# An attention and expert layer on eight cores: the fourth rows of the score tiles filled by ScalarE and GpSimd, maxima split before their transposes and stored by quarters, a lag of 12 rounds in place of 20

## The chip, the cores and the metric

The kernel runs as one program on the 8 cores of one Trainium2 chip. Each core handles 2 of the 16 batches and needs nothing of the other cores. The metric is the device time in microseconds of the slowest core; the median over runs is given, less is better. Engine names are those of the profile: PE is TensorE, with its weight loads as PEld; DVE is VectorE, ACT ScalarE, POOL GpSimd, SP SyncE, which here only issues DMAs.

## What is computed

```python
def reference(x, txt, ...):                       # x (16, 256, 64, 2), txt (16, 128, 256)
    h = tok(x)                                    # 2 Re sum_n C_n B_n exp(log_dA_n * l): (16, 256, 256)
    h = concatenate([h, txt], axis=1)             # (16, 384, 256)
    h = h + attn(layernorm(h))                    # 16 heads of 16, positions, softmax, layer norm of x + out
    h = h + ffn(layernorm(h))                     # 2 shared and 16 routed experts, top 4 by softmax
    return h

# inside attn, for a batch and a head:
logits = einsum('bhqd,bhkd->bhqk', Q, K) / scale * scale_matrix
attn = softmax(logits, axis=-1)
out = einsum('bhqk,bhkd->bhqd', attn, V) * (1.0 + yellow * eps_adaptive)
```

## The kernel before, in words

A first block (up to about 69.4 us of the profiled execution) computes the 256 image tokens from their states and splits weights into a high part, rounded to the fast 32-bit matmul type (fp32r), and a low part, the rest. Most products are made of three matmuls, high by high, high by low and low by high (`mm3`, lines 1038 to 1042).

The second block does everything else. Its order is one list of steps, `ORDER` (lines 160 to 165); every engine walks through the whole list and does its own share of each step, so the place of a step in the list sets its place in every engine's queue. Semaphores tie the engines together. `attention()` (line 116) makes the middle part of the list, `experts()` the end, and `after_attention(b)` the steps from the output projection to the gates.

Attention of one batch has 24 rounds: 8 pairs of heads by 3 tiles of 128 tokens. Each round is done twice. An "s" round (line 1160) computes the scores of 128 queries against 384 keys for the two heads of a pair, with two matmuls of 64 rows, and VectorE takes their negated maxima over the keys (`m_neg`, line 924). A transposed round, "st" (line 1175), computes keys against queries with the maxima already subtracted, ScalarE takes the exponentials (`probs`, line 763), and "av" (line 1101) multiplies them by the values, once for two "st" rounds. `LAG = 20` puts "st" 20 rounds behind "s"; the loop in `attention()` emits for each two rounds: st, st, s, s, av. So there are (2 x 24 + 20) / 2 = 34 such twos (I call them pairs of rounds): the first ten have no "st", the last ten no "s". Besides, `put` scatters the other steps over the same list: batch 1's projections from position 0, low parts of the expert weights ("w", on GpSimd, 18 pieces), the head copies and divisions ("oc", "o", "div") after each third pair, and `after_attention(0)`.

The score tile `QK[b]` is [128, 8 pairs, 2 sides, 384]. Of each four rows, three hold Q and K rows in high and low parts, stored by five DMAs from SP per half of the pairs (`store_rows`, line 630, steps "k"). The fourth row holds ones on the K side at four places, zeros elsewhere on both sides, and on the Q side at the places with ones the negated maxima, so that the transposed product subtracts them. Before: a tile `pad` is loaded and rounded in the first block (lines 324, 343), and the steps "pad" write all fourth rows of each batch by a DMA of 768 KB from SP (line 665).

Maxima, before: `PARTS = 2`, so after each 12 rounds the step "mT" (line 1167) transposes the maxima of half the pairs to 8 rows of the PSUM bank `side`; "mh" (line 751) has ScalarE copy them as the high part, followed by a one-column exponential `exp_ahead`; "ml" (line 927) has VectorE take the low part; and SP stores each with its own DMA (lines 679 to 684). The first "st" of a half waits for both stores (line 1177).

PSUM: a ring of three places (`ROUND = 3`, `places()`, line 174) is shared by "s", "st", the projections and most other products; each use waits until the use three places earlier has been read. The bank `side` is shared by "mT", "o" and keep-warm matmuls, and the bank `av_ps` belongs to "av".

Of the kernel before, what the change touches and what calls it, by code (L numbers as in the profile page):

```python
# [51 lines left out]
COPIES, HI_ROW, LO_ROW = 4, 3, 7  # L52
# [5 lines left out]
PARTS = 2  # L58
# [53 lines left out]
LAG = 20  # L112
# [3 lines left out]
def attention():  # L116

    turned = [("st", n, b) for b in range(BATCH) for n in range(ROUNDS)]
    weighed = [("av", k, b) for b in range(BATCH) for k in range(STEPS)]
    aside = [[] for _ in range(SPAN + 8)]  # L120

    def put(first, every, work):
        for n, step in enumerate(work):
            aside[int(first + every * n)] += [step]

    put(0, 1, steps("xT0 xT1 q0 k0 q1 k1 v bo hb", 1))
    put(1, 1.5, numbered("up_high", UP_PIECES, 0))
    put(11, 1.5, numbered("w", 2 * UP_PIECES, 0)[UP_PIECES:] + numbered("w", UP_PIECES, 0))
    for b in range(BATCH):
        for h in range(PARTS):  # L130
            at = QUARTER * (2 * b + h + 1)
            put(at, 1, [("mT", h, b), ("mh", h, b), ("ml", h, b)])
        for g in range(STEPS // NT):
            at = LAG + ROUNDS * b + 2 * NT * (g + 1) + 1
            put(at, 1, [("oc", g, b), ("o", g, b), ("div", g, b)])
    put(LAG + ROUNDS + 4, 1.5, after_attention(0))

    out = []
    for two in range((SPAN + 8) // 2):
        s_left, st_left = [2 * two, 2 * two + 1], [2 * two - LAG, 2 * two + 1 - LAG]  # L140
        for what in "ttssA":
            if what == "s":
                b, n = divmod(s_left.pop(0), ROUNDS)
                if b < BATCH:
                    out += [("s", n, b)]
            elif what == "t":
                turn = st_left.pop(0)
                if 0 <= turn < 2 * ROUNDS:
                    out += [turned[turn]]
            else:  # L150
                k = two - LAG // 2 - 1
                if 0 <= k < 2 * STEPS:
                    out += [weighed[k]]
            if len(s_left) == 1 and what == "s":
                out += aside[2 * two]
        out += aside[2 * two + 1]
    return out


ORDER = steps("pad", 0) + steps("pad", 1) + warm(8) + steps("ln1 pos xT0 xT1", 0) + warm(4) + steps("ln1", 1)  # L160
ORDER += steps("q0 k0 q1 k1 wl v", 0) + steps("pos", 1) + steps("bo hb", 0)
# [32 lines left out]
def fusion_kernel(nc, ssm, c_ri, log_dt, txt, rby, qk_bias, rows, freq, w_up, w_down, w_small, ident_c, pad_c, out):  # L194
# [4 lines left out]
    with ctx:  # L199
# [26 lines left out]
        with ExitStack() as placing:  # L226
            pad = sb("pad", [P // COPIES, 2 * TOK], f32r, placing)[:, :]
            pad_raw = sb("pad_raw", [P // COPIES, 2 * TOK], f32, placing)[:, :]
# [27 lines left out]
        pad_loaded = sem("pad_loaded")  # L256
# [12 lines left out]
        with tok:  # L269
# [45 lines left out]
            with nc.Block() as block:  # L315
                @block.sync
                def _(sp):
# [6 lines left out]
                    sp.dma_start(pad_raw, pad_c).then_inc(pad_loaded, 16)  # L324
# [8 lines left out]
                def _(act):  # L333
# [8 lines left out]

                    act.wait_ge(pad_loaded, 16)
                    act.activation(pad, pad_raw, ACT.Copy)
# [226 lines left out]
        max_h, max_l = ([sb(f"max_{part}{h}", [2 * PART, TOK], f32r)[:, :] for h in range(PARTS)] for part in "hl")  # L571
# [6 lines left out]
        m_neg = [sb(f"m_neg{b}", [P, NT, PARTS, 2, PART]) for b in range(BATCH)]  # L578
# [16 lines left out]
        pad_in, rows_in = [sem(f"pad_in{b}") for b in range(BATCH)], [sem(f"rows_in{m}") for m in range(KT)]  # L595
# [39 lines left out]
        def store_maxima(queue, b, h, row, src):  # L635

            queue.dma_start(QK[b][row:P:P // 2, PART * h:PART * h + PART, QSIDE, :].bitcast(f32),
                            src[h].bitcast(f32)).then_inc(max_stored[h], 16)
# [13 lines left out]
        with nc.Block() as block:  # L652
            @block.sync
            def _(sp):
# [8 lines left out]
                for what, n, b in ORDER:  # L663
                    if what == "pad":
                        sp.dma_start(QK[b][HI_ROW:P:COPIES, :, :, :].rearrange("p a s n -> p a (s n)").bitcast(f32),
                                     pad.bitcast(f32).unsqueeze(1).to_broadcast([P // COPIES, PAIRS, 2 * TOK])) \
                            .then_inc(pad_in[b], 16)
                    elif what == "k":

                        half(sp, "q", n, b)  # L670
# [8 lines left out]
                    elif what == "mT":  # L679

                        half(sp, "mT", n, b)
                        store_maxima(sp, b, n, HI_ROW, max_h)
                        drained(sp, "mT", n, b)
                        store_maxima(sp, b, n, LO_ROW, max_l)
# [17 lines left out]
            def _(act):  # L702
# [28 lines left out]
                for what, n, b in ORDER:  # L731
# [12 lines left out]
                    elif what in ("q", "k"):  # L744
                        full(act, what, n, b)
                        if b:
# [37 lines left out]
            def _(dve):  # L784
# [108 lines left out]
                for what, n, b in ORDER:  # L893
# [28 lines left out]
                    elif what == "s":  # L922
                        full(dve, what, n, b)
                        read(dve.tensor_reduce(m_neg[b][:, n % NT, n // NT // PART, :, n // NT % PART],  # L924
                                               psum(what, n, b).rearrange("p (e n) -> p e n", e=2)[:, :, 0:TOK],
                                               AX.X, ALU.max, negate=True), what, n, b, 2)
# [51 lines left out]
            def _(pool):  # L978
# [14 lines left out]
                for what, n, b in ORDER:  # L993
                    if what == "ln1":
# [4 lines left out]
                        pool.memset(v_aug[b][:, :, :, DK:DK + 1], 1.0).then_inc(vinit, 1)  # L999
                    elif what == "wl":  # L1000
# [27 lines left out]
            def _(pe):  # L1028
# [102 lines left out]
                for at, (what, n, b) in enumerate(ORDER):  # L1131
# [95 lines left out]
def _constants():  # L1227

    p = np.arange(P)
    pad = np.zeros((P // COPIES, 2, TOK), np.float32)  # L1230
    pad[[0, 1, P // 8, P // 8 + 1], KSIDE] = 1.0
    turns = (P * np.arange(NT)[None, :, None] + p[:, None, None]) / (2.0 * np.pi * 10000.0 ** (np.arange(0, D, 2) / D * 2.0))
    return {"freq": turns.astype(np.float32),
            "ident_c": np.eye(P, dtype=np.float32), "pad_c": pad.reshape(P // COPIES, 2 * TOK)}
# [51 lines left out]
```

## Time and profile before

| what | us |
|---|---|
| median of 3 runs | 281.45 |
| runs | 279.91 to 282.35 |
| the profiled execution's own time | 279.54 |
| its span, slowest core (core 7) | 277.3 |
| spans of the eight cores | 274.3 to 277.3 |
| busy, PE | 184.1 (66%) |
| busy, DVE | 179.1 (65%) |
| busy, ACT | 118.6 (43%) |
| busy, POOL | 84.2 (30%) |

A span runs from a core's first to its last instruction; the own time also has what lies around it. Busy times are averages over stages with different limits. The row by stage, "PEclk", is the TensorE clock that was granted, as a share of 2.4 GHz; 0.50 is 1.2 GHz.

### The profile page before, as it was taken

Reading aid. Unit: us, or ns where it says so; the run is one execution under the profiler, and the core shown is the slowest. Engines: PE = TensorE matmul, PEld = TensorE weight load, DVE = VectorE, ACT = ScalarE, POOL = GpSimd, SP = SyncE. Lnnn points to the kernel's source line nnn. Section 1 sums busy time; section 2 is a strip of 40 time slices with the busy share of each in tenths; the row PEclk is TensorE's granted clock in tenths of the full one; section 3 lists DMA queues with packets and bytes.
Section 4 is the critical chain, followed back from the end, with each engine's and each line's share of the span. In section 5 each row is a group of like instructions: output and inputs, shape, how many; then the busy total and the mean of one; then the engine's idle time right before and its main releaser. Section 6 shows DMA issues by size and latency. Waiting matters only on the chain.

```text
span 277.3 us, 4478 instructions; the slowest of 8 cores (274.3 to 277.3 us)
## 1 busy us (share of the span) xinstructions
PE 184.1 (66%) x1670; PEld 140.2 (51%) x1670; DVE 179.1 (65%) x412; ACT 118.6 (43%) x187; POOL 84.2 (30%) x86
## 2 busy tenths in 40 slices
PE   0000001341884985798988785869998997999994
PEld 0000001341582762333433432439997996999993
DVE  4999999999777478867888485413487324422221
ACT  5200299001131262256676476745244472434440
POOL 5000000000383999700000011004367233454452
PEclk9999999999997597559999999998999999999999
DMA  5899200000787080000000000004233000733101
GB/s 109 225 329 344 80 0 0 2 5 2 101 195 272 28 308 8 3 1 6 0 5 2 2 4 0 0 30 148 61 113 94 20 2 4 228 115 113 59 1 57
DMA packets 8757, 21.32 MB, mean 77 GB/s; under 512 B 1184, under 2 KB 4992, under 8 KB 8352
## 3 DMA queue, kind: packets, MB, share of 16 engines
q1 hardware_dynamic: 8224, 20.48, 23.9%
q10 hardware_dynamic: 512, 0.56, 1.5%
q8 instruction: 13, 0.21, 0.3%
q14 instruction: 8, 0.07, 0.1%
HBM read 13.82 MB, written 0.84 MB: 53 GB/s over the span
## 4 chain that ended last, share of the span: by engine, by line
PE 50%; DVE 13%; issue 6%; ACT 4%; POOL 1%; DVEq 0%; ACTq 0%
PE ring L1040 8%; PE ring L1041 7%; PE ring L1042 7%; PE ring L1097 6%; DVE m_neg L924 6%; PE av_ps L1112 5%; PE side L1040 2%; PE av_ps L1041 2%; PE av_ps L1042 2%; PE side L1042 2%; PE av_ps L1040 2%; PE side L1041 2%; ACT probs L763 2%; DVE stats L792 1%; PE ring L1048 1%
## 5 line engine op out<-in xcount | busy, mean ns | idle before, releaser
L989 POOL TENSOR_TENSOR act_l<-gated,act_h 128x384 fp32r<-128x384 f32 x36 | 38.2, 1062 | 60.7 <-ACT act_h L720 60.6
L924 DVE TENSOR_REDUCE m_neg<-ring 128x2 f32<-128x768 f32 x48 | 44.6, 952 | 10.5 <-PE ring L1097 10.3
L812 DVE TENSOR_TENSOR gated<-gated,gates 128x384 f32<-128x384 f32 x32 | 19.3, 602 | 47.3 <-ACT gated L709 40.4
L1097 PE MATMUL ring<-QK 64*128 64x384 f32 x192 | 38.2, 460 | 12.3 <-issue 4.2
L763 ACT ACTIVATE probs<-ring 128x768 f32<-128x768 f32 x48 | 36.5, 817 | 21.8 <-PE ring L1097 18.4
L547 PE MATMUL kps<-ZR,GR 128*32 128x32 f32 x256 | 7.3, 242 | 57.4 <-DVE mark L518 57.4
L1097 PEld LDWEIGHTS ring<-QK 64*128 64x128 f32 x192 | 18.5, 211 | 38.5 <-issue 14.4
L547 PEld LDWEIGHTS kps<-ZR,GR 128*32 128x32 f32 x256 | 6.8, 155 | 57.8 <-issue 47.7
L1040 PE MATMUL ring<-dn_h,act_h 128*128 128x256 f32 x108 | 30.6, 283 | 0.0
L1041 PE MATMUL ring<-dn_l,act_h 128*128 128x256 f32 x108 | 30.4, 281 | 0.0
L1042 PE MATMUL ring<-dn_h,act_l 128*128 128x256 f32 x108 | 30.2, 280 | 0.0
L1112 PE MATMUL av_ps<-probs,v_aug 128*32 128x384 f32 x192 | 21.4, 518 | 1.0 <-ACT probs L763 1.0
L1040 PEld LDWEIGHTS ring<-dn_h,act_h 128*128 128x128 f32 x108 | 20.3, 188 | 0.2 <-issue 0.2
L1042 PEld LDWEIGHTS ring<-dn_h,act_l 128*128 128x128 f32 x108 | 20.4, 189 | 0.0
L1041 PEld LDWEIGHTS ring<-dn_l,act_h 128*128 128x128 f32 x108 | 20.3, 188 | 0.0
L720 ACT ACTIVATE act_h<-gated 128x384 fp32r<-128x384 f32 x36 | 18.7, 518 | 0.2 <-DVE gated L812 0.2
L709 ACT ACTIVATE gated<-side 128x384 f32<-128x384 f32 x18 | 8.9, 492 | 22.6 <-PE side L1042 22.6
L709 ACT ACTIVATE gated<-av_ps 128x384 f32<-128x384 f32 x18 | 8.9, 492 | 22.1 <-PE av_ps L1042 22.0
L982 POOL TENSOR_TENSOR veps<-mv,eps_attn 128x3 f32<-128x3 f32 x2 | 0.4, 192 | 48.0 <-DVE mv L796 48.0
L1040 PE MATMUL side<-hT_h,up_h 128*128 128x384 f32 x36 | 12.6, 349 | 1.2 <-issue 1.2
L996 POOL MEMSET v_aug<- 128x768 f32 x2 | 1.5, 742 | 37.7 <-DVE eps_attn L891 37.7
L1040 PE MATMUL av_ps<-hT_h,up_h 128*128 128x384 f32 x36 | 12.6, 350 | 0.0
(191 smaller groups left out, 439.6 us busy)
## 6 DMA issues: line engine op xcount, KB each, us to landing
gates<-gate_dram SPq DMA_DIRECT2D x16, 384.0 KB, 3.6
up_raw<-in_w_up SPq DMA_DIRECT2D x1, 2304.0 KB, 17.9
dn_raw<-in_w_down SPq DMA_DIRECT2D x1, 2304.0 KB, 23.1
QK<-pad SPq DMA_DIRECT2D x2, 768.0 KB, 11.6
QK<-qk_h SPq DMA_DIRECT2D x8, 192.0 KB, 2.9
QK<-qk_h SPq DMA_DIRECT2D x4, 384.0 KB, 3.0
QK<-qk_l SPq DMA_DIRECT2D x8, 192.0 KB, 2.9
ws_raw<-in_w_small SPq DMA_DIRECT2D x1, 1040.0 KB, 11.1
```

Source lines behind the costliest of these rows:

```text
L547: ins = pe.matmul(to, left[:, c].rearrange("p a b -> p (a b)"), right[:, c].rearrange("p h w -> p (h w)"), start=left is GR, stop=left is GI)
L709: act.activation(gated[:, u % 3, :], up_ps[u % 2][:, 0:TOK], ACT.Gelu).then_inc(gelu_done, 1)
L720: act.activation(act_h[:, u % 3, :], gated[:, u % 3, :], ACT.Copy).then_inc(hi_done, 1)
L763: read(act.activation(probs[:, r % NP], psum(what, n, b).rearrange("p (e n) -> p e n", e=2)[:, :, 0:TOK], ACT.Exp), what, n, b, 2)
L812: dve.tensor_tensor(gated[:, u % 3, :], gated[:, u % 3, :], gates[at % GATE_RING][:, q % 2, :], ALU.mult) \
L924: read(dve.tensor_reduce(m_neg[b][:, n % NT, n // NT // PART, :, n // NT % PART], psum(what, n, b).rearrange("p (e n) -> p e n", e=2)[:, : ...
L989: pool.tensor_tensor(act_l[:, u % 3, :], gated[:, u % 3, :], act_h[:, u % 3, :].bitcast(f32), ALU.subtract).then_inc(lo_done, 1)
L1040: pe.matmul(to, a[0], w[0], start=first, stop=False, **more)
L1041: pe.matmul(to, a[0], w[1], start=False, stop=False, **more)
L1042: return pe.matmul(to, a[1], w[0], start=False, stop=last, **more)
L1097: ins = pe.matmul(psum(what, n, b)[:, e * BANK:e * BANK + TOK], left[rows_e], right[rows_e, p, :], start=True, stop=True)
L1112: ins = pe.matmul(av_ps[32 * j:32 * j + 32, 0:TOK], v_aug[b][:, i, 4 * g + j, :], probs[:, (r + j // 2) % NP, j % 2, :], start=i == 0, sto ...
```

## The change

The fourth rows are no longer written by a DMA. Step "zero" has ScalarE set the whole Q side of half the pairs to zero on 128 partitions, step "one" has GpSimd set the K side to one; SP's row stores wait for both. As the zero rows of the Q side meet any value of the K side harmlessly, ones need not be placed singly. The maxima are split into a high and a low part on 128 partitions, before the transposes (step "ms", VectorE), by quarters (`PARTS = 4`); one transpose group gives high and low rows together, one ScalarE copy brings them to SBUF, one DMA stores them. The table load of the exponential gets its own step "exp". `LAG` becomes 12. Batch 1's xT steps move ahead of the first "s" round, its v, and bo and hb of both batches, to later positions; batch 1's pos moves between k0 and q1 of batch 0. The order of the steps is otherwise made by the same functions, which now give 30 pairs of rounds, six of them "s" alone and six "st" alone.

```diff
-COPIES, HI_ROW, LO_ROW = 4, 3, 7
+COPIES, MAX_ROW, MAX_APART = 4, 3, 32
-PARTS = 2
+PARTS = 4
 PART = PAIRS // PARTS
 QUARTER = ROUNDS // PARTS
-LAG = 20
+LAG = 12
...
-    put(0, 1, steps("xT0 xT1 q0 k0 q1 k1 v bo hb", 1))
+    put(0, 1, steps("zero0 zero1", 1))
+    put(1, 2, steps("q0 k0 q1 k1", 1))
+    put(15, 1, steps("v", 1))
+    put(12, 1, steps("bo hb", 0) + steps("bo hb", 1))
...
         for h in range(PARTS):
-            at = QUARTER * (2 * b + h + 1)
-            put(at, 1, [("mT", h, b), ("mh", h, b), ("ml", h, b)])
+            at = QUARTER * (PARTS * b + h + 1)
+            put(at - 1, 1, [("ms", h, b), ("mT", h, b), ("mh", h, b)])
...
-ORDER = steps("pad", 0) + steps("pad", 1) + warm(8) + steps("ln1 pos xT0 xT1", 0) + warm(4) + steps("ln1", 1)
-ORDER += steps("q0 k0 q1 k1 wl v", 0) + steps("pos", 1) + steps("bo hb", 0)
+ORDER = steps("zero0 zero1 one0", 0) + warm(8) + steps("ln1", 0) + steps("one1", 0)
+ORDER += steps("pos xT0 xT1", 0) + warm(4) + steps("ln1", 1)
+ORDER += steps("q0 k0", 0) + steps("pos", 1) + steps("q1 k1 exp wl", 0) + steps("one0 one1", 1)
+ORDER += steps("v", 0) + steps("xT0 xT1", 1)
 ORDER += attention() + steps("gates", 0)
...
-                    sp.dma_start(pad_raw, pad_c).then_inc(pad_loaded, 16)
...
-                    act.wait_ge(pad_loaded, 16)
-                    act.activation(pad, pad_raw, ACT.Copy)
...
-        def store_maxima(queue, b, h, row, src):
+        def store_maxima(queue, b, h):
-            queue.dma_start(QK[b][row:P:P // 2, PART * h:PART * h + PART, QSIDE, :].bitcast(f32),
-                            src[h].bitcast(f32)).then_inc(max_stored[h], 16)
+            queue.dma_start(QK[b][MAX_ROW:P:MAX_APART, PART * h:PART * h + PART, QSIDE, :].bitcast(f32),
+                            max_rows[h % 2].bitcast(f32)).then_inc(max_stored[h], 16)
+
+        def pairs_of(b, m, side):
+            return QK[b][:, m * PAIRS // KT:(m + 1) * PAIRS // KT, side, :]
...
-                    if what == "pad":
-                        sp.dma_start(QK[b][HI_ROW:P:COPIES, :, :, :].rearrange("p a s n -> p a (s n)").bitcast(f32),
-                                     pad.bitcast(f32).unsqueeze(1).to_broadcast([P // COPIES, PAIRS, 2 * TOK])) \
-                            .then_inc(pad_in[b], 16)
-                    elif what == "k":
+                    if what == "k":
+                        sp.wait_ge(q_zero, b * KT + n + 1)
+                        sp.wait_ge(k_one, b * KT + n + 1)
...
                     elif what == "mT":
-                        half(sp, "mT", n, b)
-                        store_maxima(sp, b, n, HI_ROW, max_h)
                         drained(sp, "mT", n, b)
-                        store_maxima(sp, b, n, LO_ROW, max_l)
+                        store_maxima(sp, b, n)
...
+                    elif what == "zero":
+                        zeros = ident[:, 0:1].unsqueeze(2).to_broadcast([P, PAIRS // KT, TOK])
+                        act.activation(pairs_of(b, n, QSIDE), zeros, ACT.Copy, scale=0.0).then_inc(q_zero, 1)
+                    elif what == "exp":
+                        act.activation(exp_ahead[:, :], minus_half[:, 0:1], ACT.Exp)
                     elif what == "mh":
                         full(act, "mT", n, b)
-                        if b:
-                            act.wait_ge(max_stored[n], 32 * b)
-                        read(act.activation(max_h[n], psum("mT", n, b)[0:2 * PART, 0:TOK], ACT.Copy),
-                             "mT", n, b)
-                        act.activation(exp_ahead[:, :], minus_half[:, 0:1], ACT.Exp)
+                        if n >= 2:
+                            act.wait_ge(max_stored[n - 2], 16 * (b + 1))
+                        elif b:
+                            act.wait_ge(max_stored[PARTS - 2 + n], 16 * b)
+                        read(act.activation(max_rows[n % 2], psum("mT", n, b)[0:4 * PART, 0:TOK], ACT.Copy),
+                             "mT", n, b, 2)
...
-                    elif what == "ml":
-                        half(dve, "mT", n, b)
-                        read(dve.tensor_tensor(max_l[n], psum("mT", n, b)[0:2 * PART, 0:TOK],
-                                               max_h[n].bitcast(f32), ALU.subtract), "mT", n, b)
+                    elif what == "ms":
+                        for r in range(NT * PART * (n + 1) - ROUND, NT * PART * (n + 1)):
+                            drained(dve, "s", r, b)
+                        high, lower = (m_split[b][:, n, :, :, part] for part in range(2))
+                        dve.tensor_copy(high.bitcast(f32r), m_neg[b][:, n]).then_inc(max_high, 1)
+                        dve.wait_ge(max_high, b * PARTS + n + 1)
+                        dve.tensor_tensor(lower, m_neg[b][:, n], high, ALU.subtract).then_inc(max_low, 1)
...
+                    elif what == "one":
+                        pool.memset(pairs_of(b, n, KSIDE).bitcast(f32), 1.0).then_inc(k_one, 1)
...
                     elif what == "mT":
                         free(what, n, b)
-                        for r in range(NT * PART * (n + 1) - ROUND, NT * PART * (n + 1)):
-                            drained(pe, "s", r, b)
+                        pe.wait_ge(max_low, b * PARTS + n + 1)
                         for i in range(NT):
-                            ins = pe.transpose(psum(what, n, b)[0:2 * PART, i * P:(i + 1) * P],
-                                               m_neg[b][:, i, n].rearrange("p e q -> p (e q)"), ident[:, :])
+                            ins = pe.transpose(psum(what, n, b)[0:4 * PART, i * P:(i + 1) * P],
+                                               m_split[b][:, n, i].rearrange("p e h q -> p (e h q)"), ident[:, :])
...
                         if n % (NT * PART) == 0:
-                            pe.wait_ge(max_stored[n // (NT * PART)], 32 * (b + 1))
+                            pe.wait_ge(max_stored[n // (NT * PART)], 16 * (b + 1))
```

`m_neg` is laid out by quarters first, and `m_split` (high and low side by side) and two `max_rows` tiles of 8 rows take the place of `max_h` and `max_l`.

## Rows read from the trace of the kernel before

**Rows 1.** Windows of core 7: length, each engine's busy us (count), PEclk, DMA share, GB/s.
```profile
86.67:114.77 28.10, 22.25 (x91) 14.21 (x92) 21.02 (x29) 9.97 (x18) 25.31 (x22) 0.69 0.30 114
114.77:153.64 38.87, 34.31 (x234) 14.44 (x234) 30.18 (x44) 23.87 (x36) 1.01 (x1) 0.87 0.01 3
153.64:166.39 12.75, 10.22 (x90) 5.68 (x90) 7.86 (x26) 8.02 (x13) 1.10 (x2) 1.00 0.01 3
166.39:185.71 19.32, 13.00 (x106) 5.60 (x99) 7.99 (x41) 12.68 (x21) 1.05 (x2) 1.00 0.01 5
...
104.00:107.80 3.80, 1.60 (x8) 0.59 (x8) 3.80 (x5) 0.00 (x0) 3.80 (x4) 0.97 0.04 13
107.80:114.77 6.97, 4.80 (x17) 2.24 (x18) 6.16 (x9) 1.97 (x3) 6.97 (x7) 0.50 0.01 4
...
120.00:124.70 4.70, 4.70 (x29) 1.72 (x27) 3.12 (x4) 2.10 (x5) 0.00 (x0) 0.51 0.01 2
```

**Rows 2.** Chain of waits ahead of the first score round: start, length, what.
```profile
82.49 4.18 issue
86.67 0.44 PE ring L1097 x2
```

**Rows 3.** Timeline of SP's DMA issues: start, length, line, target<-source, count.
```profile
69.40 1.40 SPq L665 DMA_DIRECT2D QK<-pad  x2
77.85 4.71 SPq L633 DMA_DIRECT2D QK<-qk_h  x3
82.60 1.54 SPq L633 DMA_DIRECT2D QK<-qk_l  x2
...
101.54 1.25 SPq L633 DMA_DIRECT2D QK<-qk_l  x2
...
112.06 0.55 SPq L637 DMA_DIRECT2D QK<-max_l  x1
```

**Rows 4.** Timeline of GpSimd; in brackets its idle time before and what ended it.
```profile
69.68 0.74 POOL L996 MEMSET v_aug<- 128x768 f32 x1 [37.72 <-DVE eps_attn L891]
71.04 0.19 POOL L982 TENSOR_TENSOR veps<-mv,eps_ln 128x3 f32<-128x3 f32 x1 [0.62 <-DVE mv L796]
...
104.71 11.07 POOL L252 TENSOR_TENSOR up_l<-up_raw,up_h 128x512 fp32r<-128x512 f32 x9
```

**Rows 5.** Timeline of ScalarE.
```profile
34.14 1.94 ACT L352 ACTIVATE ws_h<-ws_raw 128x2080 fp32r<-128x2080 f32 x1
...
79.35 0.58 ACT L749 ACTIVATE qk_h<-ring,qkb 128x384 fp32r<-128x384 f32 x1 [0.47 <-PE ring L1042]
```

**Rows 6.** Timeline of VectorE.
```profile
78.18 1.35 DVE L910 SCALAR_TENSOR_TENSOR qk_l<-ring,qkb,qk_h 128x384 fp32r<-128x384 f32 x2
...
103.68 5.27 DVE L924 TENSOR_REDUCE m_neg<-ring 128x2 f32<-128x768 f32 x6
...
111.50 0.53 DVE L929 TENSOR_TENSOR max_l<-side,max_h 8x384 fp32r<-8x384 f32 x1
...
177.30 0.21 DVE L861 TENSOR_TENSOR pr<-l_exp,l_sum 128x48 f32<-128x48 f32 x1
```

**Rows 7.** Two lines of the kernel: durations in ns, min/median/max, first and last start.
```profile
L829 DVE SCALAR_TENSOR_TENSOR xn<-xn,rstd,pe_tab x6: 472/483/1166, 72.3 to 85.5; 128x256 f32<-128x256 f32 x6
...
L876 DVE SCALAR_TENSOR_TENSOR xa<-xn,mv,row_b x6: 473/480/1271, 163.2 to 202.7; 128x256 f32<-128x256 f32 x6
```

**Rows 8.** Chain of waits in the middle of the attention: start, length, what.
```profile
130.87 0.82 ACT probs L763
131.74 0.44 PE ring L1097 x2
132.18 0.78 PE av_ps L1112 x8
132.96 0.39 PE ring L1097 x2
133.42 0.82 ACT probs L763
...
139.12 0.49 PE side L1172 x3
```

More of the change, by code:

```diff
@@ L191, with fusion_kernel @@
 PLACE, PLACE_USES = places()
-def fusion_kernel(nc, ssm, c_ri, log_dt, txt, rby, qk_bias, rows, freq, w_up, w_down, w_small, ident_c, pad_c, out):
+def fusion_kernel(nc, ssm, c_ri, log_dt, txt, rby, qk_bias, rows, freq, w_up, w_down, w_small, ident_c, out):
     f32, f32r, i32 = mybir.dt.float32, mybir.dt.float32r, mybir.dt.int32
@@ L225, in fusion_kernel @@
         row_b = sb("row_b", [P, 4, D])
-        with ExitStack() as placing:
-            pad = sb("pad", [P // COPIES, 2 * TOK], f32r, placing)[:, :]
-            pad_raw = sb("pad_raw", [P // COPIES, 2 * TOK], f32, placing)[:, :]
         xa = [sb(f"xa{b}", [P, NT, D]) for b in range(BATCH)]
@@ L255, in fusion_kernel @@
         dt_in, ssm_in, bc_in, rby_in, cst_in = (sem(n) for n in ("dt_in", "ssm_in", "bc_in", "rby_in", "cst_in"))
-        pad_loaded = sem("pad_loaded")
         small_in, large_in, text_in = sem("small_in"), sem("large_in"), sem("text_in")
@@ L569, in fusion_kernel @@
         v_aug = [sb(f"v_aug{b}", [P, NT, HEADS, 32]) for b in range(BATCH)]
-        max_h, max_l = ([sb(f"max_{part}{h}", [2 * PART, TOK], f32r)[:, :] for h in range(PARTS)] for part in "hl")
+        max_rows = [sb(f"max_rows{h}", [4 * PART, TOK], f32r)[:, :] for h in range(2)]
         l_t, gate_t = sb("l_t", [EXPERTS, TOK])[:, :], sb("gate_t", [EXPERTS, TOK])[:, :]
@@ L577, in fusion_kernel @@
         veps, rstd = sb("veps", [P, NT]), sb("rstd", [P, NT])
-        m_neg = [sb(f"m_neg{b}", [P, NT, PARTS, 2, PART]) for b in range(BATCH)]
+        m_neg = [sb(f"m_neg{b}", [P, PARTS, NT, 2, PART]) for b in range(BATCH)]
+        m_split = [sb(f"m_split{b}", [P, PARTS, NT, 2, 2, PART]) for b in range(BATCH)]
         o_rec = sb("o_rec", [P, NT * 4])
@@ L594, in fusion_kernel @@
         centred, h2_normal = sem("centred"), sem("h2_normal")
-        pad_in, rows_in = [sem(f"pad_in{b}") for b in range(BATCH)], [sem(f"rows_in{m}") for m in range(KT)]
+        q_zero, k_one = sem("q_zero"), sem("k_one")
+        rows_in = [sem(f"rows_in{m}") for m in range(KT)]
+        max_high, max_low = sem("max_high"), sem("max_low")
         max_stored = [sem(f"max_stored{h}") for h in range(PARTS)]
@@ L923, in _ @@
                         full(dve, what, n, b)
-                        read(dve.tensor_reduce(m_neg[b][:, n % NT, n // NT // PART, :, n // NT % PART],
+                        read(dve.tensor_reduce(m_neg[b][:, n // NT // PART, n % NT, :, n // NT % PART],
                                                psum(what, n, b).rearrange("p (e n) -> p e n", e=2)[:, :, 0:TOK],
                                                AX.X, ALU.max, negate=True), what, n, b, 2)
-                    elif what == "ml":
-                        half(dve, "mT", n, b)
-                        read(dve.tensor_tensor(max_l[n], psum("mT", n, b)[0:2 * PART, 0:TOK],
-                                               max_h[n].bitcast(f32), ALU.subtract), "mT", n, b)
+                    elif what == "ms":
[5 more added lines that the diff above has]
+                        dve.tensor_tensor(lower, m_neg[b][:, n], high, ALU.subtract).then_inc(max_low, 1)
                     elif what == "div":
@@ L1161, in _ @@
                         p, i = n // NT, n % NT
-                        if n == 0:
-                            pe.wait_ge(pad_in[b], 16)
                         if p % (PAIRS // KT) == 0 and i == 0:
@@ L1229, in _constants @@
     p = np.arange(P)
-    pad = np.zeros((P // COPIES, 2, TOK), np.float32)
-    pad[[0, 1, P // 8, P // 8 + 1], KSIDE] = 1.0
     turns = (P * np.arange(NT)[None, :, None] + p[:, None, None]) / (2.0 * np.pi * 10000.0 ** (np.arange(0, D, 2) / D * 2.0))
     return {"freq": turns.astype(np.float32),
-            "ident_c": np.eye(P, dtype=np.float32), "pad_c": pad.reshape(P // COPIES, 2 * TOK)}
+            "ident_c": np.eye(P, dtype=np.float32)}
 def kernel(x, txt, L0_tok_log_dt, L0_tok_inv_A_real, L0_tok_A_imag, L0_tok_B_ri, L0_attn_rby, L0_attn_Wq, L0_attn_bq,
```

## The prediction

> **What bounds the kernel now.** I read the mean clock and span of each core first (all eight within 1.1%, clocks 0.94 to 0.95, so no die is apart), then the busy time by stages [rows 1], the chain of waits [rows 2, 8], and the queues one by one [rows 3 to 6]. The reader is to see four stages in [rows 1] between the first score round (86.67) and the experts (185.71), 99.0 us in all; what lies before 69.4 and the 91.6 us after 185.71 is not touched. From 86.67 to 114.77 only "s" rounds run, ten pairs of them, between batch 1's projections. From 114.77 to 153.64, 14 pairs run with "s", "st" and "av" together. From 153.64, ten pairs of "st" run without "s" while batch 0's after-attention chain passes; it splits at 166.39, where VectorE starts ln_stats of batch 0. No engine is full everywhere: VectorE and GpSimd lead in the first stage, TensorE and the loop through its three ring places in the second, latency in the last.
>
> In the middle stage the chain repeats [rows 8]: an exponential 0.82, two score matmuls 0.44, av 0.78, two score matmuls 0.39, and the next exponential starts 2.55 us after the first (130.87 to 133.42). VectorE's two maxima need 1.8 of that [rows 6].
>
> **The change, part by part.** The sum is made on the profiled execution (span 277.3, own time 279.54); the median shown is 281.45, 0.7% more. The schedule has 34 pairs of rounds before (2x24 rounds + lag 20, halved) and 30 after: six of "s" alone, 18 together, six of "st" alone. Four "s"-only and four "st"-only pairs become four combined ones.
>
> Term 1, start of the scores. TensorE idles 4.18 us before 86.67 [rows 2], until the fifth row store of pairs 0 to 3 lands. Those five issues take from 77.85 to 84.14 [rows 3], although their operands were there by 79.5 (the low parts of q0 and k0 end then [rows 6]); behind two pad transfers of 768 KB issued at 69.40 they crawl, while two of batch 1, with the queue free, take 1.25 [rows 3]. Without pads: about 0.6 each from the same start. Against this, POOL now has a 1536-element fill (the v_aug fill took 0.74 for 768 [rows 4], so 1.4) ahead of the fill and of the root that ln1's result waits for; it had 0.62 us of idle there [rows 4], so all is 0.7 later. ScalarE's two zero fills have 1536 elements each; 2080 took 1.94 [rows 5], so 1.45 each from 69.4 to 72.4, under ln1 and before its first transpose at 74.2: free. If that cover went it would cost up to 2.9. Rows stored: first issue 78.6, fifth issue at 81.4, landing 2.9 later: 84.3. Beside it, the moved pos of batch 1 sits between the low parts of k0 and q1 on VectorE, and v and batch 1's transposes are now ahead of s0, in what was idle time; v's add ends near 84.3 by that queue. s0 at 84.9, so -1.8 (from -2.7 to 0 if the POOL work stretches it). SP now waits for both fills before the stores; they are done by 75.
>
> A row that speaks against the change: pos's three VectorE instructions on two SBUF operands took 0.48 each as a rule, but one took 1.17, and L876's longest took 1.27 against 0.48 [rows 7]; in both cases a GpSimd operation was running. The new pair "ms" (a copy and a subtraction of 128x12, both from SBUF) runs for quarters 0 to 2 while GpSimd works through its 18 back-to-back pieces of 1.25 us [rows 4]; the old max_l read PSUM and took 0.53 [rows 6] beside the same pieces.
> The Trainium skill (SBUF — State Buffer, Who interferes with whom) says that a VectorE instruction with two SBUF inputs contends with a GpSimd instruction that reads SBUF, and that the loser blocks for the whole instruction. By that rule the subtraction of each ms waits until the running piece ends; the trace agrees, with 1.17 against 0.48. If nothing were held back the sum below would be 2.2 us lower.
> I take 0.45 for ms alone (0.21 and a wait, twice [rows 6]) and 1.95 beside GpSimd: each of its two instructions held back 0.75, as the two long cases were (1.17 and 1.27 against 0.48). Its bounds are 0.45 and 2.95 (each waiting for a whole piece).
>
> Term 2, from s0 to st0: 28.1 us before. After, VectorE has 12 maxima at 0.88 (5.27 for six [rows 6]), four low parts at 0.55 (one of 384 elements took 0.53 there), one ms: 0.45 until the first matmuls are through, then 13.2. But st0 waits for quarter 0 of the maxima: 0.45 + 6x0.88 + 3x0.55 + 0.5 (q0 waits for ScalarE, which has batch 1's zero fills, 2.9, ahead of it) = 7.9; ms 0.45; its transposes 0.5 [rows 8]; s7 0.44; then k1's six matmuls, 1.05 (the spacing of ScalarE's reads [rows 5]), which stand ahead of mh in ScalarE's queue with k1's copy 0.58 and one up_high 0.55 (512 elements, by the rate of the 2080); mh 0.48: 12.0. The store needs 2.7 from issue to the waiting matmul (112.06 to 114.77 [rows 1, 3]): 14.7. Now the maximum of a quarter needs one store after one copy, no low part behind VectorE's queue. With GpSimd in the way of ms, +1.5: 16.2. The removed max_h/max_l pair and its exp_ahead are counted in that. st0 at 101.1. Queued behind mT's store on SP are only k1's five row stores, wanted 12 rounds later; bo and hb pass behind GpSimd's pieces, and are wanted only by wo. Bounds of this term: 14.2 if ms is free and every copy quick; 20.3 if the clock is at 1.2 GHz all through: two scores and a projection, 0.88 + 1.05 at 2.4 GHz, become twice that at most, 3.9, where VectorE needs 2.3, so up to 1.0 more on each of four such pairs once its waits are taken off.
>
> Term 3, 14 combined pairs: 38.9 before. After: 14x2.56 = 35.8. v of batch 1 now falls in it: twice the columns of q, so 2.1, partly at the low clock: 2.5. Quarters: five transposes with copies, 0.25 each (an estimate: TensorE's 0.49 [rows 8], half of it in the gaps of the loop), and 0.4 twice where the copy of the heads stands ahead of mh in ScalarE's gap: 2.05. ms2 beside GpSimd, half hidden in VectorE's slack: 0.7. The clock: it fell to 1.2 GHz at 107.8 after TensorE was busy 1.60 of 3.80 us, and came back at 124.7 after 4.70 us of 4.70 busy [rows 1]. Before st0 TensorE is now again mostly idle, so st0 starts at the low level; with st, s and av together at once it is full, and I charge two pairs at 3.3, +1.5. Sum 42.6: 143.7. Bounds 38 to 46.
>
> Term 4, four combined pairs with the after-attention chain: 12.75 before for four "st"-only ones. Eight maxima join. VectorE's queue: 7.9 busy as before, eight maxima 7.0, two ms 0.9, together 15.8; it waits for ScalarE's copy of oT 0.8, for wo's matmuls 1.1 and about 1 for the ring: 18.7. Bounds: 15.8 and 12.75 + 7.0 + 0.9 = 20.7. This is where the merged rounds are paid back: VectorE had been 40% idle there.
>
> Term 5, from ln_stats to the experts: the same instructions in the same order, plus mT3's transpose under the wait for the root: 19.3.
>
> Sum: 84.9 + 16.2 + 42.6 + 18.7 + 19.3 = 181.7 against 185.71, -4.0. 279.54 - 4.0 = 275.5; times 281.45/279.54, 277.4 us.
>
> **Rivals.** (a) More is gained: GpSimd does not hold ms back and the clock stays up (-2.2, -1.5), so 271.8, on the median 273.6. For: L829's median is 0.48 beside one long case [rows 7]; against: GpSimd's pieces are without a gap [rows 4].
> (b) Nothing is gained: the first stage runs mostly at 1.2 GHz (+2.8 of the 4.1 that its bound allows) and term 4 takes its upper end (+2.0): -4.0 becomes +0.8, 282. In between lie many mixtures, centre 281. For: the clock was 0.69 over the first stage [rows 1].
> (c) Slower, by one mechanism: the clock stays at 1.2 GHz for the combined stage. A pair at that level took about 3.4 (38.9 less eleven pairs at 2.59 leaves 10.4 for the first three), 0.9 more than 2.56. The forecast carries two such pairs; it is used up when 4.0/0.9 = 4.4 more stay low, and if all 14 do, the cost is 12x0.9 + 1.7 for v: +8.5, 288. For: the level lasted 17 us, from 107.8 to 124.7, and the mean of the whole stage was 0.87 [rows 1]. Against: av was missing then, and the level rose within 4.7 us of full work.
> (d) The change does not do what it says: the fills land on a path (both +2.9 at the start). The queues at 69.4 to 74 leave no room for more than the 0.7 counted; 2 in 100, inside (b).
>
> **How the numbers follow.** Forecast 0.45, (a) 0.2, (b) 0.23, (c) 0.12. The forecast's own range is 275 to 280. For 8 in 10 I take 271.5 (a with a shorter term 4) to 282.0 (the upper half of b) and leave c out. More than 1% is about what a measurement of this kernel can tell: faster than 278.6 holds 0.38 of the forecast, all of (a) and a little of (b), 0.61; within it 0.28; slower than 284.3 is (c), 0.11.
>
> **What would show it.** No idle of 4 us ahead of the first score matmul, and it near 85; five row stores issued in about 3 us; st0 near 101, released by the max_rows store; the pairs at 2.55 once the clock is back; ms subtractions of about 1.3 us in quarters 0 to 2 and 0.2 later; ln_stats 18 to 19 us after the first of the last four combined pairs starts; 19.3 from there to the experts. The forecast fails if TensorE's clock is at 1.2 GHz beyond the third combined pair, if st0 comes after 104, or if the four pairs of term 4 take under 16.

## The result: 292.1 us, slower, and the profile after

Measured: 292.06 us, median of 4 runs (291.54 to 292.25), against 281.9 (279.91 to 282.75) for the kernel before on the same chip. The ratio is 1.0385, 95% interval 1.0338 to 1.0433: 3.9% slower. The forecast was 277.4 with a range up to 282.0; the measured time lies above it, and above every rival's time too. The profiled execution after has core spans from 283.9 to 289.4 us; before they were 274.3 to 277.3. Medians here are over all runs; the ratios leave out runs in which a die ran at a lower clock, or that lie over 1.5% above the fastest of their kernel.

The page of the slowest core (core 1) has one group that the page before could not have. The columns are line, engine, operation, names, shapes, count, then busy us and mean ns, then the idle time before.

```profile
L936 DVE CAST m_split<-m_neg 128x12 fp32r<-128x12 f32 x8 | 15.5, 1940 | 0.9
```

A product of 48 elements a row took 0.21 us before [rows 6], so 1940 ns for a copy of 12 stands out, and the mean may hide something. The view of that line gives minimum, median and maximum:

```profile
L936 DVE CAST m_split<-m_neg x8: 174/174/14301, 94.8 to 178.1; 128x12 fp32r<-128x12 f32 x8
```

One of eight took 14.3 us. VectorE's timeline on core 1 (start, length, then what) shows which: the high part of quarter 0.

```profile
92.11 1.81 DVE L929 TENSOR_REDUCE m_neg<-ring 128x2 f32<-128x768 f32 x2
94.23 0.62 DVE L915 SCALAR_TENSOR_TENSOR qk_l<-ring,qkb,qk_h 128x384 fp32r<-128x384 f32 x1 [0.30 <-ACT qk_h L748]
94.76 14.30 DVE L936 CAST m_split<-m_neg 128x12 fp32r<-128x12 f32 x1
109.09 0.17 DVE L938 TENSOR_TENSOR m_split<-m_neg,m_split 128x12 f32<-128x12 f32 x1
```

GpSimd's timeline of the same stretch ends a run without a gap at the same moment (104.10 + 4.93 = 109.03):

```profile
94.49 1.67 POOL L1020 TENSOR_TENSOR h<-image,row_b 128x256 f32<-128x256 f32 x2
96.10 0.74 POOL L1020 TENSOR_TENSOR h<-text,row_b 128x256 f32<-128x256 f32 x1
96.78 7.37 POOL L254 TENSOR_TENSOR dn_l<-dn_raw,dn_h 128x512 fp32r<-128x512 f32 x6
104.10 4.93 POOL L254 TENSOR_TENSOR up_l<-up_raw,up_h 128x512 fp32r<-128x512 f32 x4
114.25 6.36 POOL L254 TENSOR_TENSOR up_l<-up_raw,up_h 128x512 fp32r<-128x512 f32 x5 [5.22 <-ACT up_h L739]
```

It ended only because it ran dry: the next piece needs an `up_h` of ScalarE, which stands in ScalarE's queue behind k1's copy, which waits for TensorE, which waits for the split maxima. TensorE's timeline, then ScalarE's:

```profile
93.50 0.44 PE L1107 MATMUL ring<-QK 64*128 64x384 f32 x2
109.41 0.80 PE L1179 MATMUL side<-ident,m_split 128*8 128x128 f32 x3 [15.47 <-DVE m_split L938]
...
113.08 0.58 ACT L748 ACTIVATE qk_h<-ring,qkb 128x384 fp32r<-128x384 f32 x1 [18.37 <-PE ring L1052]
113.56 0.62 ACT L739 ACTIVATE up_h<-up_raw 128x512 fp32r<-128x512 f32 x1
```

Each core has exactly one such copy. On cores 1 and 3 it is quarter 0 (14.30 and 14.31 us). On the other six it is quarter 1, 10.42 to 12.75 us, with quarter 0 at 0.21 to 0.61. Core 0 as their example, VectorE's timeline:

```profile
94.10 0.21 DVE L936 CAST m_split<-m_neg 128x12 fp32r<-128x12 f32 x1
94.35 0.77 DVE L938 TENSOR_TENSOR m_split<-m_neg,m_split 128x12 f32<-128x12 f32 x1
103.12 11.85 DVE L936 CAST m_split<-m_neg 128x12 fp32r<-128x12 f32 x1
115.00 0.17 DVE L938 TENSOR_TENSOR m_split<-m_neg,m_split 128x12 f32<-128x12 f32 x1
```

The steps of the forecast, read at four starts on the slowest core: the first exponential of "st" at 117.25 (the forecast's st0, 101.1, plus the 0.8 from matmul to exponential before, is 101.9), the copy of `oT` at 161.87 (146.0: the 143.7 of the sum plus the 2.3 from 153.64 to that copy before), ln_stats at 178.38 (162.4), the table load ahead of the first expert at 196.61 (179.9, before's 183.91 less 4.0). The lateness is 15.3, 15.9, 16.0 and 16.7: all but 1.4 us of it is there at the first exponential. On core 0 that exponential is in time, at 102.24, and the 12.5 us are lost in the combined stage.

The first maximum's start, 85.67 to 86.90, against 86.94 to 87.72 before, and the 16.3 to 16.5 us from the `oT` copy to ln_stats (forecast 16.4) agree. So the question is one instruction.

### The profile page after: what moved, and what is told of

Same layout as the page of the kernel before. It is cut to its first block and busy times, and to the rows that moved or that the text cites. A ratio compares the mean times of both kernels' runs of the same rounds, so it can differ in the third digit from the quotient of the medians.

```text
span 289.4 us, 4540 instructions; the slowest of 8 cores (283.9 to 289.4 us)
## 1 busy us (share of the span) xinstructions
PE 187.2 (65%) x1682; PEld 142.0 (49%) x1682; DVE 195.4 (68%) x424; ACT 125.3 (43%) x191; POOL 89.2 (31%) x90
## 5 line engine op out<-in xcount | busy, mean ns | idle before, releaser
L817 DVE TENSOR_TENSOR gated<-gated,gates 128x384 f32<-128x384 f32 x32 | 20.0, 629 | 46.0 <-ACT gated L708 37.8
L1107 PE MATMUL ring<-QK 64*128 64x384 f32 x192 | 36.9, 451 | 7.6 <-DVE m_neg L929 3.0
L1107 PEld LDWEIGHTS ring<-QK 64*128 64x128 f32 x192 | 18.2, 207 | 32.8 <-issue 10.4
L1122 PE MATMUL av_ps<-probs,v_aug 128*32 128x384 f32 x192 | 22.5, 544 | 0.8 <-ACT probs L768 0.8
L1009 POOL MEMSET QK<- 128x1536 f32 x4 | 5.5, 1384 | 37.7 <-DVE eps_attn L896 37.7
L1179 PE MATMUL side<-ident,m_split 128*8 128x128 f32 x24 | 4.8, 320 | 17.8 <-DVE m_split L938 17.7
L936 DVE CAST m_split<-m_neg 128x12 fp32r<-128x12 f32 x8 | 15.5, 1940 | 0.9
```

The source lines that it names most:

```text
L817: dve.tensor_tensor(gated[:, u % 3, :], gated[:, u % 3, :], gates[at % GATE_RING][:, q % 2, :], ALU.mult) \
L936: dve.tensor_copy(high.bitcast(f32r), m_neg[b][:, n]).then_inc(max_high, 1)
L1107: ins = pe.matmul(psum(what, n, b)[:, e * BANK:e * BANK + TOK], left[rows_e], right[rows_e, p, :], start=True, stop=True)
L1122: ins = pe.matmul(av_ps[32 * j:32 * j + 32, 0:TOK], v_aug[b][:, i, 4 * g + j, :], probs[:, (r + j // 2) % NP, j % 2, :], start=i == 0, sto ...
```

## Experiments

The forecast held that `ms` waits for one GpSimd piece at most; I call that W. The first four runs were set up for three theories. A: a copy is shut out as long as GpSimd has another piece ready, while an instruction with two SBUF inputs waits for one piece only. B: the trace books on the copy a wait for something else. C: without the stall another wait takes its place. Theory D came after them: while GpSimd works without a gap, any VectorE instruction with two SBUF inputs, or a copy from SBUF, is shut out until the run ends. Each ratio below is to the kernel before on the same chip, with its 95% interval.

**e1_two_inputs.** Is it the cast as a form?

```diff
-dve.tensor_copy(high.bitcast(f32r), m_neg[b][:, n]).then_inc(max_high, 1)
+dve.tensor_tensor(high.bitcast(f32r), m_neg[b][:, n], m_neg[b][:, n], ALU.max).then_inc(max_high, 1)
```

> The copy of ms becomes a tensor_tensor (maximum of m_neg with itself) that writes the same values: one instruction with two SBUF inputs in place of a cast. Theory A (the cast is shut out as long as GpSimd has another piece ready; an instruction with two SBUF inputs waits for one piece only): no m_split instruction over 1.3 us on any core, ms of quarters 0 and 1 about 1.5 to 2.5 us together, time about 278 us (277 to 281), 0.985 of before. Theory B (the long cast is only where the trace books a wait for something else, an earlier maximum or TensorE): the first ms stays at 10 to 14 us, time 292. Theory C (the stall goes, but another wait takes most of its place, the max store or GpSimd's late pieces): no long m_split, time 286 to 290.

Measured 291.73 us, ratio 1.0367 (1.0312 to 1.0423). The form with two inputs is shut out likewise; VectorE's timeline of core 3:

```profile
94.90 14.29 DVE L936 TENSOR_TENSOR m_split<-m_neg 128x12 fp32r<-128x12 f32 x1
109.22 0.17 DVE L938 TENSOR_TENSOR m_split<-m_neg,m_split 128x12 f32<-128x12 f32 x1
```

A wait for one piece, W, is ruled out for either form, and with it the half of A that spared two inputs. B had the time right, 292, and still stands.

**e2_scalar_cast.** ScalarE makes the high part, VectorE only subtracts.

```diff
+elif what == "ms":
...
+    act.activation(m_split[b][:, n, :, :, 0].bitcast(f32r), m_neg[b][:, n],
+                   ACT.Copy).then_inc(max_high, 1)
...
-dve.tensor_copy(high.bitcast(f32r), m_neg[b][:, n]).then_inc(max_high, 1)
```

> The high part of ms is made by ScalarE, and VectorE keeps the subtraction. Theory A: the ScalarE copy takes 0.2 us, the subtraction at most 1.3; the hand-over between two engines costs about 0.2 each time and ScalarE's queue can hold it back in the combined pairs: 277 to 282 us. Theory B: 292, as the wait moves with the step. Theory C: 286 to 290.

Measured 291.35 us, ratio 1.0346 (1.0277 to 1.0414): A's 277 to 282 is missed, B's 292 met. The hand-over from ScalarE to VectorE, put at 0.2 in the expectation, is 0.02 to 0.04 us. The wait moves to the instruction that is left, 12.5 to 14.6 us on seven cores; core 4, and core 0, which escaped and has a span of 273.4 us:

```profile
94.20 14.60 DVE L940 TENSOR_TENSOR m_split<-m_neg,m_split 128x12 f32<-128x12 f32 x1
...
94.14 0.17 DVE L940 TENSOR_TENSOR m_split<-m_neg,m_split 128x12 f32<-128x12 f32 x1
101.65 1.10 DVE L940 TENSOR_TENSOR m_split<-m_neg,m_split 128x12 f32<-128x12 f32 x1 [0.36 <-ACT m_split L758]
```

**e3_gap.** The change as it is, but GpSimd waits for its own previous piece before each of the 18, so that a gap opens and nothing else changes.

```diff
+past = n - UP_PIECES if n >= UP_PIECES else n + UP_PIECES
+if past:
+    pool.wait_ge(large_split, past)
```

> The cast stays; GpSimd waits ahead of each of its 18 pieces for the end of the piece before, which leaves a gap between two pieces that back-to-back issue does not. Theory A: the cast gets in at the next gap, so no cast over 1.4 us once the pieces run (one beside bo or hb, which have no gap, may still wait for two or three of their instructions, up to 3); the pieces take about 0.1 us more each; time 277 to 282. A variant of A, that the cast is shut out for as long as any piece is left, gap or not: the long cast stays at 10 to 14 us, 292. Theory B: 292 too, with the long instruction unchanged.

Measured 280.44 us, ratio 0.9949 (0.9913 to 0.9986): of 292.06 us, 11.6 come back for a wait that costs GpSimd about 0.1 a piece (8.03 for six against 7.37). What is left of the long copies, 3.2 to 3.7 us on six cores, lies where bo, hb and the first of those pieces still run without a gap; core 0, VectorE, then GpSimd, whose second piece of the gapped six starts at about 97.8:

```profile
94.06 3.73 DVE L936 CAST m_split<-m_neg 128x12 fp32r<-128x12 f32 x1
106.63 0.63 DVE L936 CAST m_split<-m_neg 128x12 fp32r<-128x12 f32 x1
...
96.50 8.03 POOL L254 TENSOR_TENSOR dn_l<-dn_raw,dn_h 128x512 fp32r<-128x512 f32 x6
```

This is the decisive run: the length of GpSimd's run decides, not that of the piece. B and the variant of A, which both kept 292, fall with it.

**e4_fills.** Is it GpSimd's reading of SBUF? The 18 low parts become fills.

```diff
-low_part(pool, flat, piece * WPIECE, (piece + 1) * WPIECE).then_inc(large_split, 1)
+pool.memset(flat[1][:, piece * WPIECE:(piece + 1) * WPIECE].bitcast(f32), 0.0).then_inc(large_split, 1)
```

> The cast stays; the 18 low parts of the expert weights are left out of the computation: GpSimd fills them with zeros instead, same tiles, same count, back to back. Theory A, with the fills' shorter run (about 0.5 us each, 9 us in all against 22): the cast still waits until the run ends, but the run ends earlier, so a cast of 0 to 6 us; if fills let the cast in, none over 0.6. Time 276 to 284. Theory B: 292.

Measured 281.48 us, ratio 1.0013 (0.998 to 1.0045). The copy of quarter 0 takes 4.3 to 4.9 us, to the end of a run that is now shorter (97.34 + 1.91 = 99.25); core 0:

```profile
94.80 4.48 DVE L936 CAST m_split<-m_neg 128x12 fp32r<-128x12 f32 x1
...
94.54 2.84 POOL L1027 MEMSET dn_l<- 128x512 f32 x6
97.34 1.91 POOL L1027 MEMSET up_l<- 128x512 f32 x4
104.46 0.53 POOL L1027 MEMSET up_l<- 128x512 f32 x1 [5.21 <-ACT up_h L739]
```

Fills that read nothing shut the copy out as well. For an instruction with two SBUF inputs that is not shown, and the trace of the change speaks against it: beside GpSimd's new fills two of pos's instructions took 0.47 each, as alone. Core 1 after, VectorE, then GpSimd:

```profile
82.48 0.87 DVE L834 SCALAR_TENSOR_TENSOR xn<-xn,rstd,pe_tab 128x256 f32<-128x256 f32 x2
...
82.22 2.71 POOL L1009 MEMSET QK<- 128x1536 f32 x2
```

**e5_gap_late.** e3, and the bo and hb of batch 0 wait for the first `ms`, so that no run is there at quarter 0.

```diff
 elif what == "bo":
     full(pool, "xT", KT - 1, b)
+    if b == 0:
+        pool.wait_ge(max_low, 1)
```

> The gaps ahead of GpSimd's 18 pieces as in e3, and bo and hb of both batches, which have none, wait for quarter 0's ms. Theory D (any VectorE instruction with two SBUF inputs or a cast from SBUF is shut out until GpSimd's back-to-back run ends; a gap ends a run): the cast of quarter 0, 3.2 to 3.7 us in e3 on most cores, takes 0.2; quarters 1 and 2 stay at 0.2 to 1.3; spans fall by up to 3.5 us against e3, time 277 to 278, 0.985 of before: the forecast's size. Theory E (what is left between e3 and the forecast is not the cast but the clock and the combined pairs): less than 1 us below e3, 280.

Measured 281.24 us, ratio 0.9922 (0.9877 to 0.9966). The stall is gone as D said: no copy or subtraction of quarters 0 to 2 is over 1.25 us, quarter 0 takes 0.17 and 0.17, and the first exponential is at 100.6 to 103.2. The time is not D's. Of twelve runs four are 277.2 to 278.2, seven 281.1 to 281.7 and one 291.6; the ratio counts the four and three of the seven, and over all runs the median is within 0.2% of that of the kernel before (281.60). The 0.985 was not reached, and a gain on e3 is not shown. As E had it, the rest lies in the combined pairs and the clock: from the first exponential to the `oT` copy cores 0 and 5 need 50.5 us at a mean clock of 0.80, the others 45.7 to 47.5 at 0.87 to 0.91, and the forecast had 44.1. From 118 to 130 core 0 has a mean clock of 0.58, core 3 of 1.00 (columns as in [rows 1]):

```profile
118.00:130.00 12.00, 11.12 (x57) 4.70 (x57) 7.59 (x14) 5.20 (x8) 8.04 (x7) 0.58 0.01 3
```

```profile
118.00:130.00 12.00, 10.29 (x79) 4.57 (x79) 10.21 (x20) 8.15 (x13) 7.10 (x6) 1.00 0.02 4
```

**e6_probe.** The kernel before, plus one VectorE instruction of 128x12 on SBUF operands, beside the 18 pieces.

```diff
+elif what == "probe":
+    dve.wait_ge(probe_set, 1)
+    dve.tensor_tensor(probe[:, 1, :], probe[:, 0, :], probe[:, 0, :], ALU.max)
```

> The kernel before with one VectorE instruction added, a tensor_tensor of 128x12 with two SBUF inputs, behind the tenth score round of batch 0, while GpSimd's 18 pieces run back to back (93.5 to 115.8). Theory D: the one instruction takes 8 to 10 us, until GpSimd's last piece ends near 115.8, all maxima behind it wait, and the time rises by 7 to 10 us, to 289 to 292, 1.03 of before. Theory F (the starvation needs something else of the change, the shorter lag or the fills): it takes at most 1.3 us and the time is that of before within 0.5%.

Measured 289.25 us, ratio 1.0292 (1.0241 to 1.0344), by one instruction that nobody waits for but VectorE's own queue. It took 0.59 to 1.05 us on cores 0, 1, 2, 6 and 7, and 10.22, 10.91 and 10.24 on cores 3, 4 and 5, whose spans are 285.4 to 286.6 against 274.9 to 277.1. Core 4, VectorE and GpSimd, then VectorE on core 0:

```profile
104.60 10.91 DVE L933 TENSOR_TENSOR probe<-probe 128x12 f32<-128x12 f32 x1
...
94.53 9.97 POOL L253 TENSOR_TENSOR dn_l<-dn_raw,dn_h 128x512 fp32r<-128x512 f32 x8
104.46 11.03 POOL L253 TENSOR_TENSOR up_l<-up_raw,up_h 128x512 fp32r<-128x512 f32 x9
...
104.86 0.92 DVE L933 TENSOR_TENSOR probe<-probe 128x12 f32<-128x12 f32 x1
110.94 0.54 DVE L936 TENSOR_TENSOR max_l<-side,max_h 8x384 fp32r<-8x384 f32 x1
```

The same instruction, started 0.3 us apart, takes 0.92 or 10.91; nothing between was seen in this run. So F falls, and D's 8 to 10 us are there on three cores of eight: whether such an instruction is shut out differs from core to core. The old `max_l`, which reads PSUM, takes 0.54 beside the same run.

**e7_fills_alone.** The kernel before with the fills in place of the pads; lag 20 and the old maxima stay.

```diff
-ORDER = steps("pad", 0) + steps("pad", 1) + warm(8) + ...
+ORDER = steps("zero0 zero1 one0", 0) + warm(8) + ...
```

> The kernel before with the fourth rows filled by ScalarE and GpSimd in place of the two pad transfers, all else as before (lag 20, two halves, max_h and max_l; batch 1's transposes behind s0). By my term 1: the row stores are issued in about 3 us, the first score round starts 1.5 to 2.5 us earlier than 86.67; 279 to 280 us, 0.993 of before; if the shorter idle time also keeps TensorE's clock up from 87 to 97, up to 3 us more. Rival: the first round comes earlier but the stage is bound by VectorE and the max stores, so nothing is left by st0: same as before.

Measured 282.07 us, ratio 1.0023 (0.9994 to 1.0051). Term 1 is there: the first score round at 83.8 to 85.0, against 86.3 to 87.0 before. But it buys nothing, and 279 to 280 is missed. Batch 1's pos stands behind v, as before. GpSimd's gapless run beside it, now with the fills in it, lasts to 89.0 to 89.6, where it ended at 85.3 to 86.3, and pos's three instructions take 3.4 to 4.1 us in place of 2.3 to 2.4. So the first maximum starts at 87.7 to 89.0 (before 86.9 to 87.7) and the first exponential of "st" at 115.6 to 118.5 (113.9 to 116.4). That this is the cause was read, not tested. Core 0, VectorE, then GpSimd:

```profile
84.28 1.09 DVE L923 TENSOR_TENSOR v_aug<-ring,row_b 128x256 f32<-128x256 f32 x3 [0.87 <-PE ring L1050]
85.28 3.73 DVE L835 SCALAR_TENSOR_TENSOR xn<-xn,rstd,pe_tab 128x256 f32<-128x256 f32 x3
...
84.95 1.80 POOL L1014 TENSOR_TENSOR xn<-xn,row_b 128x768 f32<-128x768 f32 x1
86.71 2.01 POOL L1018 TENSOR_TENSOR h<-image,row_b 128x256 f32<-128x256 f32 x2
```

**e8_pool_low.** The repair: no step "ms" on VectorE at all. ScalarE rounds as in e2, and GpSimd subtracts, in its own queue.

```diff
...
+high, lower = (m_split[b][:, n, :, :, part] for part in range(2))
+pool.wait_ge(max_high, b * PARTS + n + 1)
+pool.tensor_tensor(lower, m_neg[b][:, n], high, ALU.subtract).then_inc(max_low, 1)
```

> ms without VectorE: ScalarE makes the high part, GpSimd itself subtracts, in its own queue between its pieces. Theory D: nothing of ms can be shut out, each quarter's subtraction waits for one piece at most (1.3) and takes 0.2; GpSimd's pieces start only after ms of quarter 0; VectorE is free of ms: 275 to 279 us, 0.98 to 0.99. Against it: ScalarE waits in ms for the last maximum in each quarter, which delays the exponentials by up to 0.5 per quarter, +3 in all.

Measured 278.83 us, median of 8 (277.23 to 281.42), ratio 0.9911 (0.9873 to 0.9949): in D's range, 0.9% under the kernel before and 4.5% under the change. It is the lowest median here, but the intervals of e3 and e5 overlap with its own. GpSimd's pieces now also have gaps, where its subtractions wait for ScalarE, so e8 both moves the instruction and breaks the run. GpSimd's group on its page shows the cost of the step:

```profile
L1009 POOL TENSOR_TENSOR m_split<-m_neg,m_split 128x12 f32<-128x12 f32 x8 | 1.7, 217 | 39.0 <-ACT m_split L758 39.0
```

**e9_low_lag20.** e8 with `LAG = 20`, to price the merged rounds.

> e8_pool_low with LAG 20 in place of 12: 34 pairs of rounds again, ten of them with s alone and ten with st alone; fills, split on 128 partitions by ScalarE and GpSimd, quarters as in e8. Theory P (the terms of my prediction: the merged rounds are worth something only in the four pairs merged at each end, and the store of a quarter comes early enough either way): st0 moves back to near 112 to 115, the last stage loses its eight maxima (four st-only pairs 12.7 in place of 18.8), time 280 to 282.5, ratio to the kernel before 0.995 to 1.003, so the lag is worth 1.0 to 2.5 us on top of e8's 278.8. Theory Q (what e8 gains comes from the fills and the quarters, the lag gives nothing): ratio as e8's, 0.987 to 0.995, about 278.8. In both, no VectorE instruction with SBUF operands is left in the maxima, and none is over 3 us.

Measured 284.29 us, median of 6 (281.46 to 290.31), ratio 1.0105 (1.0044 to 1.0167). Q falls. P has the sign, not the size: slower than before, and some 5 us behind e8 where at most 2.5 were expected. The excess is there at the first exponential of "st", 117.2 to 120.1, where P put st0 at 112 to 115. The profile names a second cost of this order. The subtraction of quarter 2 finds bo, hb and pieces ahead of it on GpSimd still at work and starts 2.9 us after ScalarE's copy (0.3 in e8), and TensorE waits for it; core 0, TensorE, then ScalarE and GpSimd:

```profile
104.67 0.80 PE L1181 MATMUL side<-ident,m_split 128*8 128x128 f32 x3 [1.66 <-POOL m_split L1009]
117.91 0.80 PE L1181 MATMUL side<-ident,m_split 128*8 128x128 f32 x3 [4.86 <-POOL m_split L1009]
...
114.40 0.21 ACT L758 ACTIVATE m_split<-m_neg 128x12 fp32r<-128x12 f32 x1 [8.35 <-DVE m_neg L934]
...
115.11 2.49 POOL L254 TENSOR_TENSOR dn_l<-dn_raw,dn_h 128x512 fp32r<-128x512 f32 x2
117.55 0.22 POOL L1009 TENSOR_TENSOR m_split<-m_neg,m_split 128x12 f32<-128x12 f32 x1
```

So 5 us is lag and queue together; how much each is stays open. The lag's own worth was not measured alone.

## Why the prediction was wrong

**The step that failed.** "1.95 beside GpSimd" with "Its bounds are 0.45 and 2.95 (each waiting for a whole piece)", which enters Term 2 as 1.5, and again the 0.7 for ms2. Measured in its place: 10.4 to 14.3 us for the copy alone, once on each core. I drew the upper bound from two long cases, 1.17 and 1.27 [rows 7]. The 1.17 lay in a run of GpSimd without a gap that went on for 0.6 us after it (the instruction ended at 84.70, the run at 85.28), so it had waited for a piece and got in. That is the short one of two outcomes, and it could not bound the other. The new place of `ms` is beside 18 pieces without a gap [rows 4], and I wrote so myself; a bound for a wait until nothing of them is left, from 94.8 to about 115, would have been 20 us.

That was the mechanism of a slower outcome; I had put that chance on the clock, rival (c). Its 288 also lacks the factor to the median that the other times have: 279.54 + 8.5, times 281.45/279.54, is 290.0. With the stall taken out by e8, (c) did not happen: the clock of the combined stage is 0.89 to 0.91 on all eight cores, as before. In e5 it came on cores 0 and 5, at 0.80, and cost them 6.4 us against the forecast's 44.1. Windows of e8's core 2, the combined stage and from the `oT` copy to ln_stats:

```profile
101.98:146.10 44.12, 39.03 (x271) 18.83 (x269) 30.98 (x48) 26.89 (x44) 30.14 (x30) 0.90 0.04 15
146.15:161.96 15.81, 12.51 (x86) 5.94 (x86) 12.46 (x26) 6.43 (x10) 1.26 (x3) 0.90 0.01 2
```

The Trainium skill (SBUF — State Buffer, Who interferes with whom) has the loser blocked for the whole instruction. The runs confirm that GpSimd shuts VectorE out, and differ in how long: the wait can last over many instructions, 10.2 to 14.6 us against pieces of 1.25. The measurement decides.

**The other steps, read in e8, where the failed one is absent.** Starts in us on all eight cores; forecasts as above.

| start of | forecast | e8, eight cores | after, core 1 |
|---|---|---|---|
| first maximum (s0 + 0.5) | 85.4 | 85.6 to 86.5 | 86.3 |
| first "st" exponential | 101.9 | 101.8 to 104.1 | 117.25 |
| copy of `oT` | 146.0 | 146.1 to 148.3 | 161.87 |
| ln_stats | 162.4 | 161.8 to 164.2 | 178.38 |
| table load, experts | 179.9 | 179.9 to 183.0 | 196.61 |
| span | 273.3 | 273.1 to 276.9 | 289.4 |

Added up, Terms 1 to 4 held within 2.3 us on every core. Part of that is luck: the forecast's starts hold the 1.5 and 0.7 for `ms` beside GpSimd, which e8 does not have on VectorE, so something else takes about as much. On the six cores of the change whose quarter 0 got in, `ms` took 1.0 to 1.4 us where 1.95 was charged, and the first exponential starts at 102.0 to 104.7. From the first exponential to the `oT` copy e8 needs 44.1 to 45.6 us (forecast 44.1), and from there to ln_stats 15.7 to 16.0 (16.4). The clock that was 1.00 before in that last stretch [rows 1] was 0.87 to 0.90, and the time held all the same.

**A second, smaller miss.** It is in "the 91.6 us after 185.71 is not touched", and 19.3 for Term 5. From ln_stats to the end (the span less that start), seven cores before needed 110.1 to 110.4 and core 7, on which I made the sum, 110.9. In e8 five cores need 111.9 to 112.4, core 0 114.8, cores 4 and 6 109.6 and 110.7. Of that, 1.3 lie between ln_stats and the table load (18.8 to 18.9 on six cores, against 17.5 on core 7 before). Windows of core 2 (columns as in [rows 1]), before, then e8, then e8's core 0:

```profile
180.00:184.50 4.50, 1.87 (x17) 0.85 (x14) 0.72 (x4) 2.59 (x4) 0.00 (x0) 1.00 0.29 80
```

```profile
180.80:184.50 3.70, 2.57 (x10) 2.39 (x11) 0.72 (x4) 1.28 (x1) 0.00 (x0) 0.74 0.80 264
...
180.00:190.00 10.00, 8.31 (x39) 7.68 (x33) 1.28 (x5) 4.46 (x8) 1.32 (x2) 0.66 0.39 120
```

The granted clock, 1.00 before, is 0.74 and 0.66 in e8: the stage enters the experts at 1.2 GHz on part of its way. Before, core 7 alone had it there. In size this would account for most of what lies between the forecast's ratio, 277.4/281.45 = 0.986, and e8's 0.991. That it is the cause was read from the clock column, not tested.

## What to carry to other kernels

Before you put a small VectorE instruction that reads SBUF beside GpSimd, bound its wait by the end of GpSimd's gapless run, not by one instruction, and name who queues behind it. A trace that shows only short waits does not rule the long one out. The cure is cheap: break the run with a semaphore (e3), or move the instruction to the engine that holds the run (e8). Instructions that read PSUM went through beside the same run (0.54 for `max_l` in e6). In the profile, always read minimum, median and maximum of a tiny instruction: the median here was 174 ns and the maximum 14,301.

## What the runs showed of the hardware

The shut-out has two outcomes and few between. An instruction gets in at once or at the end of GpSimd's instruction under way (0.2 to 1.3 us in `ms` and the probe), or stays out until the run ends (10.2 to 14.6; 3.2 to 4.9 where e3 and e4 end it sooner), and the same instruction does either on different cores of one run (e6: five and three). What tips it is open. In e6 starts 0.3 us apart fell on both sides. Nor does the place within GpSimd's instruction decide: in the change the copy of quarter 0 began 0.27 and 0.31 us into one on cores 1 and 3 and stayed out, and 0.28 and 0.31 into the same one on cores 4 and 5 and got in. Copies of ScalarE of the same 128x12 tile took 0.21 beside the same GpSimd work, and VectorE's maxima from PSUM 0.95 as ever.
